# Operand builds with another cast order and a third row place, two buffer sets for eight middle tiles, and statistics of eight result rows inside the last block

**Trace summary.** The page is one execution under the profiler, slowest core; times in us unless marked ns, Lnnn a source line. Parts: engine busy times, 40 slices in busy tenths (PEclk is TensorE's granted clock), DMA queues, the critical chain, the costliest instruction groups (busy, mean ns, idle before and its releaser), DMA issues.

```text
span 6077.7 us, 79094 instructions; the slowest of 8 cores (6062.4 to 6077.7 us)
## 1 busy us (share of the span) xinstructions
PE 5599.9 (92%) x25176; PEld 2523.6 (42%) x25176; DVE 4039.3 (66%) x4815; ACT 2138.2 (35%) x3033; POOL 636.3 (10%) x796
## 2 busy tenths in 40 slices
PE   3899979999989869999999999999995999999992
PEld 1344434444434424444444444444442444444441
DVE  6777656665558866555555565555555888888865
ACT  3333343433232232222222223223223454444431
POOL 0000000110006510000000000000000122222111
PEclk8999989999999979999999999999997999999996
DMA  4323221122333352221212211222211466666666
GB/s 126 111 91 123 79 87 70 72 72 87 121 122 114 113 159 76 78 73 70 70 70 70 70 70 70 70 76 77 73 63 63 132 131 131 133 136 136 130 109 125
DMA packets 196215, 584.20 MB, mean 96 GB/s; under 512 B 23680, under 2 KB 23696, under 8 KB 195808
## 3 DMA queue, kind: packets, MB, share of 16 engines
q1 hardware_dynamic: 115200, 352.37, 17.4%
q0 software_dynamic: 76000, 209.99, 15.5%
q10 hardware_dynamic: 4608, 16.78, 0.8%
HBM read 428.06 MB, written 150.99 MB: 95 GB/s over the span
## 4 chain that ended last, share of the span: by engine, by line
PE 86%; DVE 6%; issue 4%; DMA 2%; ACT 1%; DVEq 0%; POOL 0%; SPq 0%; ACTq 0%; POOLq 0%
PE pa L472 8%; PE pa L474 8%; PE pa L476 8%; PE pc L472 8%; PE pc L476 8%; PE pc L474 8%; PE pb L472 8%; PE pb L474 8%; PE pb L476 8%; PE pd L476 4%; PE pd L474 4%; PE pd L472 4%; DVE bl L1165 2%; DVE tmp L1180 1%; ACT bh L780 1%
## 5 line engine op out<-in xcount | busy, mean ns | idle before, releaser
L897 DVE TENSOR_TENSOR rlo<-ssum,rhi 128x1024 bf16<-128x1024 f32 (+1 forms) x880 | 960.8, 1092 | 573.0 <-ACT rhi L554 572.7
L554 ACT CAST rhi<-ssum 128x1024 bf16<-128x1024 f32 (+1 forms) x880 | 786.3, 894 | 1370.4 <-PE pa L476 692.9
L883 DVE TENSOR_TENSOR ssum<-stg 128x1024 f32<-128x1024 f32 (+1 forms) x880 | 911.9, 1036 | 51.3 <-DVE rlo L897 37.4
L472 PE MATMUL pa<-bh,rhi 128*128 128x512 bf16 x2304 | 877.8, 381 | 34.4 <-DVE tmp L942 34.4
L472 PE MATMUL pb<-bh,rhi 128*128 128x512 bf16 x2304 | 874.8, 380 | 24.1 <-DVE bl L1165 24.1
L474 PE MATMUL pa<-bl,rhi 128*128 128x512 bf16 x2304 | 878.4, 381 | 0.0
L476 PE MATMUL pa<-bh,rlo 128*128 128x512 bf16 x2304 | 877.6, 381 | 0.0
L474 PE MATMUL pb<-bl,rhi 128*128 128x512 bf16 x2304 | 875.1, 380 | 0.0
L476 PE MATMUL pb<-bh,rlo 128*128 128x512 bf16 x2304 | 874.8, 380 | 0.0
L472 PE MATMUL pc<-bh,rhi 128*128 128x512 bf16 x2304 | 873.2, 379 | 0.9 <-DVE tmp L947 0.6
L476 PE MATMUL pc<-bh,rlo 128*128 128x512 bf16 x2304 | 873.2, 379 | 0.0
(11 more groups left out here) (248 smaller groups left out, 5687.2 us busy)
## 6 DMA issues: line engine op xcount, KB each, us to landing
stg<-w SPq DMA_DIRECT2D x256, 512.0 KB, 5.7
stg<-wif SPq DMA_DIRECT2D x128, 512.0 KB, 6.9
stg<-w2b SPq DMA_DIRECT2D x256, 256.0 KB, 5.4
fo_d<-tmp POOLq DMA_DIRECT2D x256, 256.0 KB, 4.4
z_d<-tmp POOLq DMA_DIRECT2D x128, 256.0 KB, 2.6
stg<-z_d POOLq DMA_DIRECT2D x64, 512.0 KB, 6.0
stg<-wgg SPq DMA_DIRECT2D x32, 512.0 KB, 5.4
stg<-woo SPq DMA_DIRECT2D x32, 512.0 KB, 6.0
```

Source lines behind the costliest of these rows:

```text
L472: te.matmul(bk[p][:], ah, bcol(bh[p], col0 + k), start=st, stop=False, skip_group_check=cont)
L554: act.copy(out=rhi[q % RING][:, 0:n], in_=src).then_inc(S["hi"], 1)
L883: ve.tensor_tensor(ssum[m % 2][:, 0:n], quarter(s, k0), quarter(s, k1), op).then_inc(S["sum"], 1)
L897: ve.tensor_sub(rlo[q % RING][:, 0:n], src, rhi[q % RING][:, 0:n]).then_inc(S["lo"], 1)
```

**Old kernel.**

- median of 3 runs: 6078.18 us (6074.67 to 6722.63)
- profiled execution, own time: 6079.3 us
- its span, slowest core (all cores): 6077.7 us (6062.4 to 6077.7)
- granted TensorE clock, mean: 0.963 to 0.966
- TensorE / VectorE / ScalarE / GpSimd busy: 92% / 66% / 35% / 10%
- chain that ended last: TensorE 86%, VectorE 6%, issue 4%, DMA 2%, ScalarE 1%

**Task.**

```python
x = hidden_states                                # (4, 2048, 2048) float32
h = layernorm(x)
i, f, g = h @ Wi.T, h @ Wf.T, h @ Wg.T
gate = sigmoid(f); v = silu(i) * (1 - gate)
o_t = gate_t * o_{t-1} + v_t                     # scan over tokens
o = rms_norm(o) * gnorm_w * g * sigmoid(g)
x = x + layernorm(o @ Wo)
h = layernorm(x)
hid = silu(h @ W1.T) * (h @ W3.T)                # 8192 wide
hid = fwht(hid)                                  # Walsh-Hadamard, 128-row part and 64-row part
x = x + layernorm(hid @ W2.T)
```

**Patch.** In builds ScalarE's casts come in the order of the operands (0 to 6), the two cast out of TensorE's banks last; the two low parts out of those banks are evicted behind the first two casts of the next pair. Stages I and O get a third row place; the first pair of I and of O is loaded ahead of the waits that the other pairs still have. The eight tiles ahead of W use two sets of cast buffers, banks and result places, with the cast of the next pair ahead of the current pair's operands. Result rows of W's last block are loaded in the order 0, 8, 1, 9, ...; eight of them are loaded, squared and summed during the block's last four steps, into the halves of `bh` and `bl` that the block does not read.

```diff
+        FO_ORDER = [row for m in range(8) for row in (m, m + 8)]
+        def fo_home(k):
+            at = 2048 * (k % 8) + (1024 if k >= 8 else 0)
+            return scr[:, at:at + 1024]
+        def fo_row_at(s, p):
+            i = STEPS[s][1]
+            if STEPS[s][0] == "W" and i >= 60 and p in (1, 4):
+                return 2 * (i - 60) + (p == 4)
+            return None
+        z_half = [(zhb, zlb), (T(6).bitcast(BF16), T(7).bitcast(BF16))]
+        z_out = [zf[0], zf[1], T(11, 2), T(13, 2)]
...
-        HI_ORDER = (0, 1, 5, 6, 2, 3, 4)
...
 # SyncE, pair_rows(src, stage, first, last)
+                    turn = 2 if stage == "C" else 3
+                    if j >= turn:
+                        sp.wait_ge(S["blo"], lows(n - turn + 1))
+                        sp.wait_ge(S["bla"], 2 * (n - turn + 1))
...
+            for r in range(3):
+                sp.wait_ge(S[f"dxn{r}"], 16 * len(range(r, NT, 3)))
+            pair_rows(xn_d, "I", 0, 1)
             sp.wait_ge(S["prod"], 7 * FIRST["I"])
             sp.wait_ge(S["cs"], NT)
-            pair_rows(xn_d, "I")
+            pair_rows(xn_d, "I", 1)
...
+            sp.wait_ge(S["fz_mm"], 4)
+            sp.wait_ge(S["do1"], 16)
+            sp.wait_ge(S["do2"], 16)
+            pair_rows(og_d, "O", 0, 1)
             sp.wait_ge(S["do1"], 16 * NPAIR)
             sp.wait_ge(S["do2"], 16 * NPAIR)
-            pair_rows(og_d, "O")
+            pair_rows(og_d, "O", 1)
...
+            def fo_rows(m):
+                s = FIRST["W"] + 56 + m
+                for key in (f"E{s % 2}", f"F{s % 2}", "Ta", "Tb"):
+                    sp.wait_ge(S["d" + key], STORED[key, s])
+                if m >= 4:
+                    sp.wait_ge(S["prod"], NPROD)
+                for k in (2 * m, 2 * m + 1):
+                    sp.dma_start(out=fo_home(k), in_=rows(fo_d, FO_ORDER[k])).then_inc(S[f"fo{k}"], 16)
             for s in range(FIRST["F"] + 2, NSTEP):
                 weights(s)
-            ... (wait for all stores, then 16 loads)
+                if s >= NSTEP - 4:
+                    fo_rows(s - (NSTEP - 4))
+            for m in range(4, 8):
+                fo_rows(m)
 # ScalarE, sides(stage), for each pair j
-                    side_hi(m, lxa[r], lxb[r], j, 0)
-                    side_hi(m, lxa[r], lxb[r], j, 1)
+                    side_hi(m, xa, xb, j, 0)
+                    side_hi(m, xa, xb, j, 1)
+                    if j:
+                        bank_lo(stage, m - 1, j - 1, 5)
+                        bank_lo(stage, m - 1, j - 1, 6)
+                    side_hi(m, xa, xb, j, 2)
+                    side_hi(m, xa, xb, j, 3)
+                    side_hi(m, xa, xb, j, 4)
                     bank_hi(stage, m, j, 5)
                     bank_hi(stage, m, j, 6)
-                    side_hi(m, lxa[r], lxb[r], j, 2)
-                    bank_lo(stage, m, j, 5)
-                    side_hi(m, lxa[r], lxb[r], j, 3)
-                    bank_lo(stage, m, j, 6)
-                    side_hi(m, lxa[r], lxb[r], j, 4)
 # ScalarE, ahead of W
-            for n in range(8):
-                z_part(n, 0)
-                z_part(n, 5)
-                z_part(n, 6)
+            z_cast(0)
+            z_cast(1)
+            for k in range(4):
+                z_evict(2 * k)
+                z_evict(2 * k + 1)
+                if k < 3:
+                    z_cast(2 * k + 2)
+                    z_cast(2 * k + 3)
+                act.wait_ge(S["zev"], 4 * k + 4)
+                for p7 in range(7):
+                    side_hi(PAIR0["W"] + k, z_out[2 * k % 4], z_out[2 * k % 4 + 1], k, p7)
 # VectorE, ahead of W
+            z_low(0)
+            z_low(1)
+            for k in range(4):
+                if k < 3:
+                    z_low(2 * k + 2)
+                    z_low(2 * k + 3)
+                ve.wait_ge(S["zev"], 4 * k + 4)
+                side_sums(PAIR0["W"] + k, xa, xb, k)
+                side_low(PAIR0["W"] + k, xa, xb, k, 6)
 # in run("W"), on ScalarE and on VectorE
+                        elif stage == "W" and fo_row_at(s, p) is not None:
+                            fo_square(fo_row_at(s, p))     # ScalarE; VectorE: fo_sums(...)
```

More of the change, by code:

```diff
@@ L156, in X, with fo_sq @@
             return scr[:, i * 1024:(i + 1) * 1024]
+        FO_ORDER = [row for m in range(8) for row in (m, m + 8)]
+        def fo_home(k):
+            at = 2048 * (k % 8) + (1024 if k >= 8 else 0)
+            return scr[:, at:at + 1024]
+        def fo_sq(k):
+            return X(16 + 2 * (k % 4))
+        def fo_row_at(s, p):
[3 more added lines that the diff above has]
+            return None
         def half(ap, c):
@@ L218, in ring_of, with pair_at @@
         def ring_of(stage, j):
[L220 to L223, removed]
+            if stage == "C":
+                return j % 2, j // 2 + 1
+            r = j % 3 if stage == "F" else (j + 2) % 3
+            before = {"I": (4, 4, 0), "O": (7, 6, 3), "F": (10, 8, 6)}[stage]
+            return r, before[r] + j // 3 + 1
+        def pair_at(stage, j):
+            r, _ = ring_of(stage, j)
+            if stage == "I" and r == 2:
+                return T(11, 2), T(13, 2)
+            return lxa[r], lxb[r]
         def quarter(s, k):
@@ L290, in stat_rows, with pair_rows @@
                     sp.dma_start(out=X(j % 8), in_=rows(src, j)).then_inc(S[f"xs{j % 8}"], 16)
-            def pair_rows(src, stage):
-                for j in range(NPAIR):
+            def pair_rows(src, stage, first=0, last=NPAIR):
+                for j in range(first, last):
                     r, _ = ring_of(stage, j)
                     n = PAIR0[stage] + j
[L296 to L300, removed]
+                    turn = 2 if stage == "C" else 3
+                    if j >= turn:
+                        sp.wait_ge(S["blo"], lows(n - turn + 1))
+                        sp.wait_ge(S["bla"], 2 * (n - turn + 1))
+                        if stage == "F":
                             sp.wait_ge(S["dx2"], 32 * (j - 2))
-                    elif j >= 2:
-                        sp.wait_ge(S["blo"], lows(n - 1))
-                        sp.wait_ge(S["bla"], 2 * (n - 1))
                     if n_pair[r]:
@@ L309, in pair_rows @@
                     n_pair[r] += 1
-                    sp.dma_start(out=lxa[r], in_=rows(src, j)).then_inc(S[f"xa{r}"], 16)
-                    sp.dma_start(out=lxb[r], in_=rows(src, j + 8)).then_inc(S[f"xb{r}"], 16)
+                    xa, xb = pair_at(stage, j)
+                    sp.dma_start(out=xa, in_=rows(src, j)).then_inc(S[f"xa{r}"], 16)
+                    sp.dma_start(out=xb, in_=rows(src, j + 8)).then_inc(S[f"xb{r}"], 16)
+            def fo_rows(m):
[6 more added lines that the diff above has]
+                    sp.dma_start(out=fo_home(k), in_=rows(fo_d, FO_ORDER[k])).then_inc(S[f"fo{k}"], 16)
             weights(0)
@@ L319, in _ @@
                 weights(s)
+            for r in range(3):
+                sp.wait_ge(S[f"dxn{r}"], 16 * len(range(r, NT, 3)))
+            pair_rows(xn_d, "I", 0, 1)
             sp.wait_ge(S["prod"], 7 * FIRST["I"])
             sp.wait_ge(S["cs"], NT)
-            for r in range(3):
-                sp.wait_ge(S[f"dxn{r}"], 16 * len(range(r, NT, 3)))
-            pair_rows(xn_d, "I")
+            pair_rows(xn_d, "I", 1)
             for s in range(FIRST["I"] + 2, FIRST["O"] + 2):
                 weights(s)
+            sp.wait_ge(S["fz_mm"], 4)
+            sp.wait_ge(S["do1"], 16)
+            sp.wait_ge(S["do2"], 16)
+            pair_rows(og_d, "O", 0, 1)
             sp.wait_ge(S["do1"], 16 * NPAIR)
             sp.wait_ge(S["do2"], 16 * NPAIR)
-            pair_rows(og_d, "O")
+            pair_rows(og_d, "O", 1)
             for s in range(FIRST["O"] + 2, FIRST["F"] + 2):
@@ L397, in z_rows, with first_z_rows @@
                     te.matmul(ph[c][:], c_h64[:], half(zlb, c), start=False, stop=True).then_inc(S["zm"], 1)
+            def first_z_rows(n):
+                te.wait_ge(S["zl"], n + 1)
+                if n >= 2:
+                    te.wait_ge(S["zev"], 2 * (n - 1))
+                elif n == 0:
+                    te.wait_ge(S["h64"], 16)
+                    te.wait_ge(S["ze0"], NDH)
+                    te.wait_ge(S["ze1"], NDH)
+                else:
+                    te.wait_ge(S["eC22"], FIRST["W"])
+                hi, lo = z_half[n % 2]
+                for c, bank in enumerate(((ph[0], ph[1]), (pc, pd))[n % 2]):
+                    te.matmul(bank[:], c_h64[:], half(hi, c), start=True, stop=False)
+                    te.matmul(bank[:], c_h64[:], half(lo, c), start=False, stop=True).then_inc(S["zm"], 1)
             def side_banks(stage):
@@ L413, in side_sums @@
                     te.wait_ge(S[f"xb{r}"], 16 * loads)
-                for t, x in enumerate((lxb[r], lxa[r])):
+                if j == 0 and FIRST[stage]:
+                    te.wait_ge(S["eC22"], FIRST[stage])
+                xa, xb = pair_at(stage, j)
```

(98 more changed lines are left out.)

**Estimate beforehand.** TensorE was taken to bound nearly the whole kernel, with gains only in its waits: 22 + 11 + 15 + 14 + 12 - 8 = 66 us, kept as 64, so 6014 us, range 5992 to 6040.

**Effect.** Faster: a run takes 1.6% less time than it did.

The changed kernel takes 5979.11 us against 6074.67 to 6078.18 us: a ratio of 0.984, 95% interval 0.9811 to 0.9868, so about 97 us or 1.6% faster. Many executions of all kernels here had one die at a lower granted clock and were longer; the times, ratios and lengths quoted are of executions, or of the die, without that, and for each experiment this is one execution, for the old order in the changed kernel one die.

A forecast was written before the change was run, and what follows sets the result against it.

The forecast's parts named there:

- leaves its work alone: Whole kernel: TensorE's work stays unchanged; the change acts only on its idle waits, under 300 us in all.
- the argument behind W: Behind W: eight rows move into W's last four steps, six others need not wait for the last stores; 22 us off.
- I and O: Stages I and O: early first pair leaves some 5 us of first waits, third place removes most later ones; 15 and 14 us off.
- C, 12 us forecast: Stage C: the new order frees VectorE's normalizing from casts queued behind TensorE's banks, eight waits of 55.6 us; 12 us off.
- F, 8 us slower forecast: Stage F: loads set the pace (35.6 us), banks are emptied only after the next pair's first two casts; 8 us more.
- three operations of about 0.59 us: Stage F: delay for most pairs from emptying the banks after two casts of the next pair; 8 us more.
- The rival that was named: Late emptying holds TensorE by three casts in all 32 pairs (about 57 us), squares stall W; about 6115 us, no separate chance.
- ahead of W, 11 us forecast: Ahead of W: two sets let tiles overlap, VectorE's and ScalarE's work per pair stays; 11 us off 54.7 us of waits.
- its own sum of 66: Whole kernel: 22 + 11 + 15 + 14 + 12 - 8 = 66 us off, of which the forecast kept 64.

**Why the prediction was wrong in size and right in direction.**

**What the gain is made of.** The kernel became 97 us faster because six stretches in which TensorE stood idle got shorter: C's build by 21 us, I's by 15, O's by 14, F's by 6, the stretch ahead of W by 17 and the one behind W by 24, while W and G kept their length. On the slowest core 75 of 101 us are idle time; the other 25.7 are the same matmuls at a higher granted clock (0.973 against 0.963). The forecast, by which the change "leaves its work alone", had that term at nothing. The largest single cause that experiments isolated is the cast order: alone on the old kernel it took the time from 6076 to 6044 us, and with it alone taken back in the new kernel C became 22 us longer and F 7.

**Right: the size and the argument behind W.** Forecast 22 us, measured 24. The argument was that eight of 16 rows leave the wait: it went from 48.3 to 25.3 us, and the four steps that took the rows in did not grow (W 1258.4 and 1258.1 us).

**Right in size, partly by luck: I and O.** Forecast 15 and 14 us, measured 15 and 14. The forecast said that the early first pair leaves some 5 us of a first wait of 14, since VectorE ends the last stage first, and that the third place takes most of the later waits; by its own numbers that is some 9 us from the early pair and 5 or 6 from the third place. Measured, the shares are the other way round. With the first pair loaded late again the stages became 5.8 and 5.1 us longer, since 8.0 us of I's first wait stay even with the early pair (1.9 for VectorE, and 6.1 for a cast of ScalarE that the forecast did not have). The other 9 us stayed, also with the old cast order; 4.6 and 4.8 us of each gain are TensorE's busy time at a higher granted clock (0.982 to 0.992 in I, 0.962 to 0.980 in O). The third place is what is left for the rest, and no run shows it by itself.

**Too small: C, 12 us forecast, 21 measured.** The mechanism was named rightly: normalizing is held up by casts queued behind TensorE's banks. The step that failed is its size: no sum stood behind the 12 us, only TensorE's 55.6 us of waits, which do not say how much of them is VectorE's work and how much its own waiting. VectorE's waits do: before the change it spent 32.6 us of this build on ScalarE's casts, and all of that left. The gain was 21 and not 33 us because 10.0 us came back as waits for rows. The Trainium skill says ("PSUM — Partial Sum Buffer", section "Engine vs sequencer instructions") that the queues of ScalarE, VectorE and GpSimd are strict FIFO. The trace agrees: a cast whose operand was ready by 126.66 us ran at 129.49, behind two casts that waited for TensorE.

**Wrong: F, 8 us slower forecast, 6 faster measured.** The forecast said that loads set the pace in F, that the late emptying of the banks adds "three operations of about 0.59 us" for most pairs, and it counted the new order's gain in C alone. Two steps failed. The first is the added delay. It is there: in the changed kernel's trace a pair's rows come at 2130.25 us and TensorE's sums start at 2132.01, with two casts and the evictions between them:

```profile
2130.25 1.14 ACT L868 CAST bh<-tmp 128x512 bf16<-128x512 f32 x2 [6.85 <-DMA tmp<-x_fm]
2131.30 1.06 ACT L881 CAST bl<-pa 128x512 bf16<-128x512 f32 x2
2132.01 2.04 PE L478 MATMUL pa<-tmp,c_id 128*128 128x512 f32 x2 [8.10 <-ACT bl L881]
```

But it lies beside the path. With the evictions put back into their own pair, F took 2509.6 us instead of 2510.1. The second is the gain that was put at nothing: in F, too, VectorE's low parts stood behind the casts out of the banks. Its waits for casts in F's build before the change (2121 to 2236 us):

```profile
DVE bl L1165 <- ACT bh L780: 21.7, 16, 4.3
```

After it there are none, and with the old order alone put back F became 6.6 us longer. The chain of waits shows one such place: from the rows of a pair to the next normalizing it took 8.9 us before the change (start, us, what), through TensorE's sums and ScalarE's casts,

```profile
2132.93 2.04 PE pa L418 x2
2141.87 0.68 DVE tmp L1208
```

and 4.4 us after it, through two casts and VectorE's low parts:

```profile
2078.08 1.15 ACT bh L868 x2
2082.51 0.59 DVE tmp L1327
```

The chain of waits of the changed kernel through F's build (2066 to 2180 us), by line, says what paces it:

```profile
by line: DMA tmp<-ao_d 25.2%; DMA y_fm<-tmp 22.2%; DMA tmp<-x_fm 13.9%; issue 11.1%; DVE tmp L1332 3.7%; DVE tmp L1327 3.5%; DVE bl L1284 2.3%; POOL tmp L1579 1.8%; PE pa L478 1.7%; PE pa L479 1.5%; ACT bh L868 1.3%; PE pa L532 1.3%; ACT bl
```

61% of it is transfers: load, normalize on VectorE, add the input by DMA, store, and then the next load into that place. TensorE's part of a pair has slack. VectorE's normalizing is in that loop, which is how 21.7 us of its waits could become a gain; only 6 us did, because its waits on transfers rose from 14.9 to 30.7 us. That the transfers now hold the rest is read from the chain; no run took them away.

**The rival that was named was real, in another place.** The prediction's way to a slower kernel was that the late emptying of the banks holds TensorE up, by three casts in each pair. It did cost 10 us, in C: with the evictions in their own pair C took 736.0 us against 746.2, and the kernel 5963.06 us against 5979.11. It acts less through TensorE's late sums than through the row places: C has two, each comes free only behind those evictions, and VectorE then waited 10.0 us for rows; without the delay those waits were gone. F, I and O, with three places, lost 2 us or less to it, which is no more than the scatter. That the third place is the reason is an inference; no run gave C one.

**Too small: ahead of W, 11 us forecast, 17 measured.** The forecast kept VectorE's and ScalarE's work per pair in a row; the step that failed is how much of it. Measured, a pair went from 16.95 to 11.86 us: the casts and matmuls of the next pair run while the present one is built, and what stays in a row is one chain of casts, sums and low parts, and the evictions. This is read from the timeline; no run took it apart.

The three terms account for the miss: 9 us in C, 14 in F and 6 ahead of W are 29 of the 33 us between the forecast gain of 64 and the measured 97; the rest is 2 us behind W and 2 us that the forecast took off its own sum of 66.

**What to carry to other kernels.**

Within an engine's queue, put operations that wait for another engine's round trip last, behind all that a third engine waits for; the engine that is the limit (here VectorE, 79 us of work in a build of 114) tells by its own waits what that is worth, better than the waits of TensorE at the end of the chain. A result held back in order to fill a queue also holds its input buffer: in the stage with two buffers that cost 10 us here, in those with three no more than the scatter of 2 us. A delay that is plain to see in a timeline is priced only once the chain of waits passes through it. Idle time taken from TensorE can bring more than itself: here the granted clock rose with it, and some 5 of the 15 us in I and of the 14 in O were the same matmuls done faster.

**What was not expected of the hardware.**

In F's build a load that adds into rows already on the chip (512 KB) took 8.2 us from issue to landing in the median and the stores beside it 9.0 us, with the DMA engines 78% busy over the build (74% before the change). The build shortened by only 6 us although VectorE's waits for casts, 21.7 us, all went away; its waits for transfers grew by 15.8 us.
